# Attention's context product head by head, and the semilinear state weights kept dense

## The edit

The context product is made head by head into 32x32 squares, with two pairs in the two halves of its PSUM tile, and one copy takes a whole pair. In the semilinear phase win0, wout0, win, wout and wrow hold 32 columns per group of heads in place of 128. Products with them go head by head on 32x32 squares (row_scores, output); updates are made straight into those squares (head_sums) and VectorE adds them in one instruction (moved). After the second step VectorE spreads win to a block-diagonal win_all, which the scores of the second chunk use, and wrow comes from VectorE's transpose of 32x32 blocks, where it came from TensorE transposes and a copy by ScalarE. The start copies win0 and wout0 in one instruction each.

```diff
-        ps_at, ps_av = m.ps("at", [P, KC, P]), m.ps("av", [P, 2, KC, P])
+        ps_at, ps_av = m.ps("at", [P, KC, P]), m.ps("av", [P, 2, 512])
...
             def context(t, j):
...
-                pe.wait_ge(av_cp.sem, av_cp.at(t.r, j))
-                for u in range(U):
-                    b, g = u % 2, u // 2
-                    rows = slice(b * 64, b * 64 + W)
-                    mm = nc.tensor.matmul(ps_av[:, b, g, :], V[t.p][rows, j, g * P:(g + 1) * P], AT[rows, g, :],
-                                          start=True, stop=True)
+                pe.wait_ge(av_cp.sem, av_cp.at(t.r, j - 1))
+                m.settle(pe)
+                for g in range(KC):
+                    for b in range(2):
+                        rows, to = slice(b * 64, b * 64 + W), (j % 2 * KC + g) * L
+                        for hq in range(HQ):
+                            one = slice(hq * HD, (hq + 1) * HD)
+                            mm = nc.tensor.matmul(ps_av[one, b, to:to + L], V[t.p][rows, j, g * P + hq * HD:g * P + (hq + 1) * HD],
+                                                  AT[rows, g, hq * L:(hq + 1) * L], start=True, stop=True)
...
-                for hq in range(HQ):
-                    rows = slice(hq * HD, (hq + 1) * HD)
-
-                    mm = nc.scalar.activation(
-                        cT[t.p][rows].rearrange("p c (q b) -> p b c q", b=BG)[:, 2 * j:2 * j + 2],
-                        ps_av[rows, :, :, hq * L:(hq + 1) * L], ACT.Copy)
-                mm.then_inc(av_cp.sem, 1)
+                half = slice(j % 2 * KC * L, (j % 2 + 1) * KC * L)
+                nc.scalar.activation(cT[t.p][:].rearrange("p c (q b) -> p b c q", b=BG)[:, 2 * j:2 * j + 2],
+                                     ps_av[:, :, half].rearrange("p b (c q) -> p b c q", c=KC), ACT.Copy).then_inc(av_cp.sem, 1)
...
-            def add_own_heads(i, ch, fill, j, old, new):
+            def moved(i, fill, old, new):
 
                 dve.wait_ge(*back.full(i, fill))
-                g4 = grad[:, j, :].rearrange("p (g n) -> p g n", g=KC)
-                nc.vector.tensor_tensor(g4, back.bank(fill, KC), bc(head, 1, KC), ALU.mult).then_inc(back.read["dve"].sem, 1)
+                step_ = back.bank(fill)[:, 0:KC * BD].rearrange("p (g n) -> p g n", g=KC)
+                nc.vector.tensor_tensor(new[:], step_, old[:], ALU.add).then_inc(back.read["dve"].sem, 1)
                 dve.wait_ge(*back.used(i, fill))
-                return nc.vector.tensor_tensor(new[:], old[:], g4, ALU.add)
...
-            def step_weights(i, ch, it):
-                ch.link(add_own_heads(i, ch, f"gi{it}", 0, wout, wout))
-                add_own_heads(i, ch, f"go{it}", 1, win0 if it == 0 else win, win).then_inc(w_done.sem, 1)
+            def step_weights(i, it):
+                moved(i, f"gi{it}", wout, wout)
+                moved(i, f"go{it}", win0 if it == 0 else win, win)
+                if it == 0:
+                    dve.sem_inc(w_done.sem, 1)
+                    return
+                nc.vector.tensor_tensor(win_all[:].rearrange("p g (h n) -> p g h n", h=HQ), bc(win[:], 2, HQ),
+                                        bc(head.rearrange("p (h n) -> p h n", h=HQ), 1, KC), ALU.mult).then_inc(w_done.sem, 1)
+                nc.vector.transpose(wrow[:].rearrange("p g n -> p (g n)"), wout[:].rearrange("p g n -> p (g n)")).then_inc(row_done.sem, 1)
...
+            def row_scores(i, fill, w_, x, tok):
+
+                pe.wait_ge(*back.free(i, fill))
+                m.settle(pe)
+                out = back.bank(fill, KC)
+                for g in range(KC):
+                    for h_ in range(HQ):
+                        r = slice(h_ * HD, (h_ + 1) * HD)
+                        last = nc.tensor.matmul(out[r, g, :], w_[r, g, :], x[r, g, tok], start=True, stop=True)
+                last.then_inc(back.filled.sem, 1)
+
+            def head_sums(i, fill, x, by):
+
+                pe.wait_ge(*back.free(i, fill))
+                out = back.bank(fill)[:, 0:KC * BD].rearrange("p (g n) -> p g n", g=KC)
+                for g in range(KC):
+                    for h_ in range(HQ):
+                        r = slice(h_ * HD, (h_ + 1) * HD)
+                        last = nc.tensor.matmul(out[r, g, :], x[:, g, r], by(g)[:, r], start=True, stop=True)
+                last.then_inc(back.filled.sem, 1)
...
+                m.settle(pe)
                 for g in range(KC):
-                    nc.tensor.matmul(out[:, g, :], w_row[:, g, :], qhT[c][:, g, :], start=(g == 0), stop=False)
+                    for h_ in range(HQ):
+                        r = slice(h_ * HD, (h_ + 1) * HD)
+                        nc.tensor.matmul(out[r, g, :], w_row[r, g, :], qhT[c][r, g, :], start=(g == 0), stop=False)
...
-                blocks(i, back, "si0", KC, [(win0[:, g, :], key[:, g, halves[0]]) for g in by_g])
+                row_scores(i, "si0", win0, key, halves[0])
...
-                blocks(i, back, "up", KC, [(vt[0][:, g, :], e[0][:, 0, g * P:(g + 1) * P]) for g in by_g])
+                head_sums(i, "up", vt[0], lambda g: e[0][:, 0, g * P:(g + 1) * P])
...
-                blocks(i, back, "gi0", KC, [(vt[0][:, g, :], atT[:, 0, g, :]) for g in by_g])
+                head_sums(i, "gi0", vt[0], lambda g: atT[:, 0, g, :])
...
-                transposes(i, back, "wo", [wout[:, g, :] for g in by_g])
```

More of the change, by code:

```diff
@@ L1251, in _ @@
                         last.then_inc(av_cp.sem, 1)
-LINKS = (1 + 4) + (2 + 4) + 2 * 4
+LINKS = (1 + 4) + (2 + 4) + 2 * 3
 BACK = [("vt0", "act"), ("sc0", "dve"), ("si0", "dve"), ("khT1", "act"), ("qhT1", "act"), ("qk10", "dve"),
@@ L1288, in fast_phase @@
         oT = m.sb("oT", [P, KC, GT])
[L1289 to L1292, removed]
+        own0, w_rows = m.sb("own0", [P, KC, HQ * DI]), k["weights"]["aWout_rows"]
+        BD = BG * DI
+        win0, wout0, wrow0 = m.sb("win0", [P, KC, BD]), m.sb("wout0", [P, KC, BD]), w_rows
+        win, wout, wrow = m.sb("win", [P, KC, BD]), m.sb("wout", [P, KC, BD]), m.sb("wrow", [P, KC, HD])
+        win_all = m.sb("win_all", [P, KC, P])
         at, atT = m.sb("at", [P, 2, KC, P]), m.sb("atT", [P, 2, KC, P])
@@ L1296, in fast_phase @@
         Wo, Wp, Wo2, Wlr = w["xWo"], {n: w[f"aW{n}"] for n in "qkv"}, w["aWo"], w["aWlr"]
-        bo, conv, wi, wt, wr = w["xbo"], w["conv"], w["aWin"], w["aWout"], w["aWout_rows"]
+        bo, conv, wi, wt = w["xbo"], w["conv"], w["aWin"], w["aWout"]
         wsum = m.sb("wsum", [P, 3, KC])
@@ L1312, in fast_phase @@
         s_done, a_done, n_done, w_done = m.count("s", 2), m.count("a", 2), m.count("n", 2), m.count("w", 3)
+        row_done = m.count("row")
         x2_done, kept = m.count("x2"), m.count("kept")
@@ L1378, in _ @@
             st = Chain(pool, slink, 0, m.settle)
-            for buf in (win0, wout0, wrow0, own0):
-                last = nc.gpsimd.memset(buf[:], 0.0)
-            st.link(last)
+            for dst, src in ((win0, wi), (wout0, wt)):
+                nc.gpsimd.tensor_copy(dst[:].rearrange("p g (b d) -> p g b d", b=BG), bc(src[:], 2, BG))
+            st.link(nc.gpsimd.memset(own0[:], 0.0))
             for hq in range(HQ):
[L1383 to L1387, removed]
+                rows = slice(hq * HD, (hq + 1) * HD)
+                last = nc.gpsimd.tensor_copy(own0[rows, :, hq * DI:(hq + 1) * DI], wi[rows])
             last.then_inc(setup.sem, 1)
@@ L1603, in group @@
                     back.skip_reads(dve, "dve", i, "qk10", "qk11", "qk12", "qk13")
-                add_own_heads(i, ch, "up", 0, wout0, wout).then_inc(w_done.sem, 1)
+                moved(i, "up", wout0, wout)
+                dve.sem_inc(w_done.sem, 1)
                 if not last:
@@ L1622, in group @@
                 ahead("q2", "q1", "v1", "k2")
-                step_weights(i, ch, 0)
+                step_weights(i, 0)
                 ahead("k0")
@@ L1641, in group @@
                 ahead("q3", "k3")
-                step_weights(i, ch, 1)
+                step_weights(i, 1)
                 ahead("v3", "v2")
@@ L1756, in output @@
                 out, w_row = back.bank(f"o{c}", KC), wrow if c else wrow0
+                if c:
+                    pe.wait_ge(row_done.sem, row_done.at(t.r, 1))
+                m.settle(pe)
                 for g in range(KC):
-                    nc.tensor.matmul(out[:, g, :], w_row[:, g, :], qhT[c][:, g, :], start=(g == 0), stop=False)
+                    for h_ in range(HQ):
+                        r = slice(h_ * HD, (h_ + 1) * HD)
+                        nc.tensor.matmul(out[r, g, :], w_row[r, g, :], qhT[c][r, g, :], start=(g == 0), stop=False)
                 for g in range(KC):
@@ L1821, in group @@
                 pe.wait_ge(w_done.sem, w_done.at(i, 1))
-                blocks(i, back, "so0", KC, [(wout[:, g, :], v[:, g, halves[0]]) for g in by_g])
+                row_scores(i, "so0", wout, v, halves[0])
                 if has_prev:
@@ L1835, in group @@
                 pe.wait_ge(*back.used(i, "ti0"))
```

(18 more changed lines are left out.)

## The computation

```python
# attention: 5 interpolated samples per query and head
scores = einsum('bhqd,bhqkd->bhqk', Qh / sqrt(HD), sk)
attn = softmax(scores, axis=-1)
ctx = einsum('bhqk,bhqkd->bhqd', attn, sv)
...
# semilinear: a scan over 2 chunks of 16 tokens; W_in, W_out are (b, 4, 16 heads, 32)
k_h = softmax(einsum('blhd,bDhd->blhD', kch, W_in)) * lrch[..., 1:]
q_h = softmax(einsum('blhd,bDhd->blhD', qch, W_in))
qk = where(mask, einsum('bqhD,bkhD->bhqk', q_h, k_h), 0.0)
o = einsum('bqhD,bDhd->bqhd', q_h, W_out) + einsum('bhqk,bkhd->bqhd', qk, vch)
W_out = W_out + einsum('bnhD,bnhd->bDhd', k_h, vch)
for _ in range(2):
    Wc, Kc, Vc = concat([W_in, W_out]), concat([kch, vch]), concat([vch, kch])
    attn = softmax(einsum('bqhd,bkhd->bhqk', Wc, Kc) * scale)
    G_out, G_in = split(-einsum('bhqk,bkhd->bqhd', attn, Vc), 2)
    W_in = W_in - lrch[:, :1, :, :1] * G_in
    W_out = W_out - lrch[:, :1, :, 1:] * G_out
```

## The kernel as it stood

| what | value |
|---|---|
| time, median of 3 (lowest to highest) | 1140.51 us (1135.56 to 1141.27) |
| the profiled execution's own time | 1136.24 us |
| its span | 1134.3 us |
| TensorE matmul (PE) | 1004.2 us busy, 89% |
| TensorE weight load (PEld) | 732.6 us, 65% |
| VectorE (DVE) | 749.9 us, 66% |
| ScalarE (ACT) | 442.6 us, 39% |
| GpSimd (POOL) | 255.1 us, 22% |

### One profiled run, no edit

One profiled execution on the slowest core, in us unless ns is written; L12 is line 12 of the kernel. 1 busy time (PEld: TensorE's weight loads), 2 busy tenths in 40 slices (PEclk: granted clock), 3 DMA queues, 4 the chain that ended last, 5 costly groups with the idle time before them and its releaser, 6 DMA issues. The chain is left out here.

```text
span 1134.3 us, 21819 instructions
## 1 busy us (share of the span) xinstructions
PE 1004.2 (89%) x7772; PEld 732.6 (65%) x7772; DVE 749.9 (66%) x1668; ACT 442.6 (39%) x954; POOL 255.1 (22%) x317
## 2 busy tenths in 40 slices
PE   5996599999999877799999999999999967947997
PEld 4885255555565546487877869696877847744543
DVE  4565267777767764578887879887887868441332
ACT  1121125666665752253444434252444424210110
POOL 0434736566555322000000000000000000012553
PEclk9998799999999968899999999999999978856999
DMA  4381300121110110000101010010100122154541
GB/s 147 112 325 70 117 31 32 65 62 62 44 37 1 57 56 22 32 7 1 56 2 57 2 53 5 1 57 2 56 1 20 41 100 84 71 222 177 174 154 39
DMA packets 27799, 75.25 MB, mean 66 GB/s; under 512 B 4606, under 2 KB 9150, under 8 KB 25664
## 3 DMA queue, kind: packets, MB, share of 16 engines
q1 hardware_dynamic: 20256, 53.12, 13.1%
q0 software_dynamic: 5152, 12.59, 3.5%
q10 hardware_dynamic: 2304, 8.39, 1.8%
HBM read 56.79 MB, written 22.81 MB: 70 GB/s over the span
## 5 line engine op out<-in xcount | busy, mean ns | idle before, releaser
L1045 ACT ACTIVATE aw_cT<-aw_psum_av 32x256 f32<-32x256 f32 x128 | 80.2, 627 | 33.2 <-PE aw_psum_av L961 32.1
L2215 PE MATMUL ex_psum_y<-ex_We,ex_gT 128*128 x184 | 84.7, 605 | 0.0
L587 POOL TENSOR_TENSOR aw_wtent<-aw_tent,aw_e 128x800 f32<-128x800 f32 x32 | 49.4, 1544 | 126.0 <-DVE aw_e L583 124.3
L1397 POOL COPY fw_x<-fw_x 128x1024 f32<-128x1024 f32 x4 | 4.2, 1039 | 302.2 <-DMA xh_scr<-fw_x 302.2
L1700 PE MATMUL fw_psum_front<-all_even,all_aWq 128*128 128x256 f32 x256 | 63.3, 397 | 7.0 <-PEq L250 7.0
L1700 PE MATMUL fw_psum_front<-all_even,all_aWk 128*128 128x256 f32 x256 | 60.4, 380 | 0.0
L1700 PE MATMUL fw_psum_front<-all_even,all_aWv 128*128 128x256 f32 x256 | 59.9, 382 | 0.0
L473 PE MATMUL pj_psum_q<-pj_hT,pj_Wq 128*128 128x256 f32 x256 | 59.0, 390 | 0.0
L1700 PEld LDWEIGHTS fw_psum_front<-all_even,all_aWq 128*128 128x128 f32 x256 | 49.4, 198 | 14.6 <-issue 7.5
L930 PE MATMUL ld_psum_kv<-all_xWv,aw_c 128*128 128x512 f32 x128 | 58.8, 602 | 0.0
L930 PE MATMUL ld_psum_kv<-all_xWv,all_even 128*128 128x512 f32 x128 | 58.5, 602 | 0.0
(11 more groups left out here) (287 smaller groups left out, 2266.6 us busy)
## 6 DMA issues: line engine op xcount, KB each, us to landing
ex_We<-expert SPq DMA_DIRECT2D x1, 8192.0 KB, 22.8
aw_craw<-ctx SPq DMA_DIRECT2D x8, 704.0 KB, 4.7
pj_x<-x_tok SPq DMA_DIRECT2D x8, 512.0 KB, 3.9
q_scr<-pj_QT ACTq DMA_DIRECT2D x8, 512.0 KB, 2.9
aw_Qr<-q_scr SPq DMA_DIRECT2D x8, 512.0 KB, 3.3
c_scr<-aw_cT ACTq DMA_DIRECT2D x8, 512.0 KB, 3.5
all_wide<-c_scr SPq DMA_DIRECT2D x8, 512.0 KB, 4.6
all_wide<-x_lb SPq DMA_DIRECT2D x8, 512.0 KB, 5.4
```

The source lines that it names most:

```text
L587: return eng.tensor_tensor(self.wtent[:], self.tent[r][:], bc(self.e[:].rearrange("p u k -> p (u k)"), 2, self.wr), ALU.mult)
L1045: mm = nc.scalar.activation(cT[t.p][rows].rearrange("p c (q b) -> p b c q", b=BG)[:, 2 * j:2 * j + 2], ps_av[rows, :, :, hq * L:(hq + 1) * ...
L2215: mm = nc.tensor.matmul(ps_y[:, r % 2, :], gT[r % 2][:, c, :], We[:, bass.ds(which, 1), c, :].rearrange("p o d -> p (o d)"), start=(c == 0 ...
```

## Measured

Run time went up by 1.9%.

| | before | after |
|---|---|---|
| time, median (lowest to highest) | 1140.76 us (1135.56 to 1141.27, 4 runs) | 1159.47 us (1155.66 to 1163.05, 4 runs) |
| ratio, 95% interval | | 1.019 (1.0161 to 1.0219): slower, by 1.9% |
| span of the profiled execution | 1134.3 us | 1159.6 us |
| first attention product after the start to the first semilinear product | 133.78 to 431.89: 298.1 us | 134.75 to 449.29: 314.5 us |
| from there to the last gate score product | to 1001.79: 569.9 us | to 1026.28: 577.0 us |

The profiled executions differ by 25.3 us (the medians by 18.7), of which 16.4 us arise in the attention and 7.1 us in the semilinear phase.

What follows compares the result with a forecast made beforehand. TensorE was taken to bound the kernel where the change acts (busy 58.95 of 60 and 78.01 of 80 us). Gains of 11 + 5 + 27 + 3 = 46 us, less 5 us for new waits, gave 1099 us, range 1083 to 1119.

Steps and rivals of the forecast that it cites:

- 5 us for new waits: Whole kernel: 5 us taken off the summed gain of 46 us for waits that the change might add.
- Small products cost what the scores cost: Attention and semilinear products: context of 64 instructions about 0.8 us (was 1.16), update of 32 about 0.45 us (was 1.1).
- The rival I named: Small products cost per instruction what 128x32 strips cost (1.08 us for 32); kernel ends near 1170 us; slower given 0.05.
- 11 us from the context: Attention: each pair's context product falls from 1.16 to about 0.8 us, 0.35 us x 32 pairs = 11 us.
- 5 us in the last round: Attention's last round, where TensorE waits for copies: four per pair (2.54 us) become one of about 0.6 us, saving 5 us.
- 27 us from the semilinear products: Semilinear phase: cheaper weight updates and dropped transposes save net 3.4 us x 8 rounds = 27 us.
- 3.2 + 0.6 - 0.3 us: Semilinear, per round: five updates save 3.2 us, four dropped transposes 0.6 us; 32x32 squares lose at most 0.3 us.
- the last round's 3 us: Semilinear phase: VectorE's saving of some 4 us per round is hidden except in the last round, giving about 3 us.

## Afterwards

### Why the prediction was wrong

I forecast 1099 us, a gain of 46 us less 5 us for new waits; the kernel took 1159.47 us, a loss of 1.9%.

**The main cause: the change made the attention loop outgrow what TensorE keeps of its program, and in both loops TensorE then stood still at the jump back and fell to half its clock.** In the attention loop one pass holds 1184 matmuls and 1184 weight loads (240.9 to 318.3 us), where before it held 800 of each; in the semilinear loop 1420 of each, where before it held 900. At the two jumps back of each loop TensorE stood still for 3.6 to 3.7 us in the attention and 4.7 to 5.0 us in the semilinear phase, and eight times within dense runs of small matmuls for 1.1 to 2.5 us: 12 stops, 30.1 us, in which it waited for nothing that the profile shows. After the jump back the granted clock was 0.50 for several microseconds.

The number that shows it: with the same products and TensorE's loops written out, the kernel took 1124.54 us, 35 us less than after the change (32 us by the ratios to the kernel before of the same chip, 0.9909 against 1.019), while writing out the loops of the kernel before changed nothing (1136.61 us; ratio 1.0001, 0.9982 to 1.002). So the change is worth 12 us (1136.61 - 1124.54) where there is no jump back, and costs 19 us where there is. In the attention it is the length of the loop and not its new products: the kernel before, with scores repeated until a pass had 1184 matmuls and none of the new products, showed eight stops, 13.6 us, and took 1167.6 us, of which some 18 us were the added work; the new context products in a loop brought back to 800 matmuls, by leaving out three quarters of the scores, showed none over 0.6 us. For the semilinear loop only the jump is shown: 14.9 us of the phase went when it was written out. That loop was fetched anew before the change too (29 packets of program code looped, 25 written out) and stood 1.7 to 1.9 us at its jump back, at next to no cost; why it stands 4.7 to 5.0 us now is open.

The page Runtime: NRT & Kernel Launch of the Trainium skill (Instruction fetch mechanics) says that instructions come in blocks of 256 ahead of use, and that a taken branch to a block that is not held stops the engine. The trace agrees as far as it can: packets of 16.4 KB (1.62 MB / 99), and stops at the jump back that go when it is written out. The length of a block in instructions no run here shows. What the page takes as held is a window of two such blocks, 512 instructions; here a loop of 800 matmuls and 800 weight loads was held (12 packets of code, against 24 written out), and the measurement decides. The same section gives TensorE's store as 2048 instructions; a pass of 928 matmuls and as many weight loads was fetched anew all the same (30 packets).

**"Small products cost what the scores cost": right.** I had priced each small product by the scores of the attention, which have its form. The context of a pair took 0.76 us (forecast 0.8), an update 0.46 us (0.45), the squares 1.08 us. What failed is the step from there to the end, that TensorE's time shrinks by the sum of what its products save.

**The rival I named was the wrong one; that its time came close is luck.** I thought that the small products might cost as much per instruction as products cut into strips of 128x32 (1.08 us for 32), and that the kernel would end near 1170 us. The time was close to that, for another reason: per instruction the products cost what was forecast, but there were nearly 1.5 times as many matmuls (11388 against 7772), and the loops were longer for it. I counted instructions only as a price per piece, never as the size of a loop.

**"11 us from the context": mostly not returned, even without stops.** I took TensorE for the only bound in the attention because it was 98% busy. Two runs speak against it. With three quarters of the score matmuls left out, TensorE had some 13 us less to do, and the attention took 297.6 us against 298.1. With the attention part of the change alone on top of that, in a loop as long as before, no stop was left and the rounds before the last took 4.2 us less (the whole kernel 5.2 us less by the medians, where the runs spread by 6 to 8 us). Once per round TensorE waited there for VectorE's attention weights, 0.61 us before, 1.50 with the scores left out, 1.91 with the change on top. This wait gives back some 3 us of the 11 (an estimate: 0.4 us x 7 rounds); the rest is not separated.

**"5 us in the last round" of the attention: right.** From its first transposes to the first semilinear product the last round took 36.1 us before (395.79 to 431.89 us) and 29.4 after (419.94 to 449.29), 6.8 us less; with the loops written out it took 32.2.

**"27 us from the semilinear products": mis-sized.** (My terms, 3.2 + 0.6 - 0.3 us, make 3.5 us a round, not the 3.4 that I used.) With the loops written out the phase took 562.1 us against 569.9, so 7.8 us for this term and the last round's 3 us together; 4.8 of them arose behind the middle rounds (149.6 us before, 144.8 written out, from 852.21 and 845.07 us to the end of the phase), so the middle rounds gave little. In an undisturbed round (62.5 us before, 61.9 after, from one update of W_out to the next) the five updates and the four transposes that went saved 2.7 us, start to start, not 3.8; some 2.1 us came back. Of that 0.3 us are the squares, as allowed for, 0.2 us a new wait for VectorE, and the rest lies in products whose form is unchanged, mostly some 0.1 us each, 0.2 to 0.3 us for three of them, as the scores of the second chunk (2.01 to 2.29 us for both). The page TensorEngine Tiling (Array Packing) of the Trainium skill (Tiling Modes, Key Properties) says that a change of tiling mode drains the engine, which may be a part of it; no run here separates it.

**"5 us for new waits": far too small.** The looped kernel took 35 us longer than the written-out one. 20.7 us of that are stops (30.1 against 9.4 in the profiled executions); the rest fits the half clock behind them, but no run takes the two apart.

### What to carry to other kernels

Before a product is cut into many small ones inside a loop, count the matmuls and weight loads of one pass, and look at the instruction packets in the stretch: if they rise with the passes, the loop is being fetched anew, and its jump back can cost several microseconds and the clock after them (here 1.7 to 5.0 us; the shortest were hidden by a later wait). Writing the loop out on the engine concerned took that away here, at no cost elsewhere. Dense runs of small matmuls stopped even so, in code that was still being fetched; whether long products put between them would help was not tried. And a 98% busy engine need not return what its pieces save: find the next wait in the round first, here VectorE's 0.61 us.

### What the runs showed that I had not expected

- A loop near the limit gives way early. A pass of some 800 matmuls and 800 loads was kept (12 instruction packets in the attention). With 128 of each more, by scoring one pair in four twice, it was fetched again (30 packets) and the kernel lost 26.3 us, of which 6 us were the added work. The semilinear loop, with 900 of each, was not kept either, so the limit seems to lie between 800 and 900 (an estimate; the loops differ in their other instructions).
- The semilinear loop of the kernel before was fetched on every pass already (29 packets looped, 25 written out) and stood 1.71 and 1.93 us at its jump back, which the profile put down to VectorE. Writing it out moved that time into a later wait for VectorE and won nothing. With 1420 matmuls a pass the loop stopped for 4.7 to 5.0 us, and writing it out won 14.9 us. Why the stop grew is not settled.
- Straight code stops too where it is dense: six stops of 0.8 to 2.4 us in the written-out attention, each inside a run of small matmuls (64 of them take 0.74 to 0.76 us).
- The granted clock does not mind small squares (1.00 over a stretch with 845 matmuls in 40 us), but a stop of 4.73 us brought it to 0.50.
